# Key selection cut into short passes between the dense units, and a third dense head in half of the tiles

## The diff under test

In the tiles with at most 8 key blocks 3 heads are dense and 5 gathered; in the others it stays 2 and 6. A dense unit of such a tile has one table row group of 3 x 128 columns instead of two of 2 x 128, so there are 32 units of 384 columns instead of 16 of 512, and 16 table loads of 384 KB instead of 8 of 512 KB. The selection of a tile is given out in 39 short passes (41 with three dense heads) instead of 11 longer steps, and the passes are placed evenly between the dense units of a slot. The buffers of row numbers and weights go from two to three; some scratch buffers share memory.

```diff
-DENSE = 2
-GATHER = HEADS - DENSE
-UJ = CH // (DENSE * P)
-UNITS = 32 // UJ
+DENSE = 3
+LONG = 8
+VALUES = 0.5
+KEYS = 0.6
+SCALE = 0.6
...
+def dense_heads(t):
+    return DENSE if extent(t) <= LONG else DENSE - 1
+def gather_heads(t):
+    return HEADS - dense_heads(t)
+def rows_a_unit(t):
+    return CH // (dense_heads(t) * P)
+def units(t):
+    return 32 // rows_a_unit(t)
...
     def choosing(self, t):
-        steps = [("similar", t), ("halves", t, 0), ("halves", t, 1), ("candidates", t)]
-        steps += [("choose", t, k) for k in range(4)]
-        steps += [("less", t), ("weigh", t), ("rows", t, 0), ("rows", t, 1)]
-        if DENSE:
-            steps += [("ranks", t)]
-        return steps
+        steps = [("similar", t)]
+        steps += [("halves", t, piece, part) for piece in range(2) for part in range(5)]
+        steps += [("candidates", t, part) for part in range(3)]
+        steps += [("choose", t, part) for part in range(5)]
+        steps += [("less", t), ("weigh", t)]
+        steps += [("rows", t, half, part) for half in range(2) for part in range(3)]
+        return steps + [("ranks", t, part) for part in range(1 + 2 * dense_heads(t))]
...
-            half = (len(units[n]) + 1) // 2
-            block(units[n][:half])
-            out += beside[n]
+            steps = [((2 * k + 1) / (2 * len(held[n])), 0, at) for k, at in enumerate(held[n])]
+            steps += [((2 * k + 1) / (2 * len(beside[n])), 1, step) for k, step in enumerate(beside[n])]
+            steps.sort(key=lambda one: one[0:2])
...
             if n > 0:
-                out += [("values", n - 1)]
+                own.append((VALUES, [("values", n - 1)]))
             if n + 1 < len(self.slots):
-                out += [("keys", n + 1)]
+                own.append((KEYS, [("keys", n + 1)]))
             if ahead is not None:
-                out += [("scale", ahead, 0)]
-            block(units[n][half:])
+                own.append((SCALE, [("scale", ahead, 0)]))
+            for x, kind, step in steps:
+                while own and own[0][0] <= x:
+                    out += own.pop(0)[1]
+                if kind == 0:
+                    unit(step)
+                else:
+                    out.append(step)
...
-    row = [sb(f"row{k}", [P, GATHER, TOPK], U32, c) for k in range(2)]
-    mixw = [sb(f"mixw{k}", [P, HEADS, TOPK], F32, c) for k in range(2)]
+    row = [sb(f"row{k}", [P, HEADS, TOPK], U32, c) for k in range(3)]
+    mixw = [sb(f"mixw{k}", [P, HEADS, TOPK], F32, c) for k in range(3)]
```

More of the change, by code:

```diff
@@ L1015, in __init__ @@
         self.late = self.steps()
-        self.wide, self.narrow, self.part, self.unit = {}, {}, {}, {}
+        self.wide, self.narrow, self.part, self.unit, self.chunk = {}, {}, {}, {}, {}
+        self.chunks = []
         nw = nn = npart = 0
@@ L1039, in heads @@
     def heads(self, t):
-        dense, rest = list(range(GATHER, HEADS)), list(range(GATHER))
-        if t < 2 or not dense:
+        dense, rest = list(range(gather_heads(t), HEADS)), list(range(gather_heads(t)))
+        if t < 2:
             return rest + dense
@@ L1044, in heads, with gathers, units @@
         for k, hd in enumerate(dense):
-            out += rest[k * GATHER // DENSE:(k + 1) * GATHER // DENSE] + [hd]
+            out += rest[-(-k * len(rest) // len(dense)):-(-(k + 1) * len(rest) // len(dense))] + [hd]
         return out
     def first_dense(self, t):
-        return self.number[t, GATHER] if DENSE else t * HEADS + HEADS - 1
+        return self.number[t, gather_heads(t)]
     def choosing(self, t):
-        steps = [("similar", t), ("halves", t, 0), ("halves", t, 1), ("candidates", t)]
-        steps += [("choose", t, k) for k in range(4)]
-        steps += [("less", t), ("weigh", t), ("rows", t, 0), ("rows", t, 1)]
-        if DENSE:
-            steps += [("ranks", t)]
-        return steps
+        steps = [("similar", t)]
[5 more added lines that the diff above has]
+        return steps + [("ranks", t, part) for part in range(1 + 2 * dense_heads(t))]
+    def gathers(self, t):
+        return sum(gather_heads(k) for k in range(t + 1))
+    def units(self, t):
+        return sum(units(k) for k in range(t + 1))
     def steps(self):
         beside = {n: [] for n in range(-1, len(self.slots))}
-        units = {n: [] for n in range(-1, len(self.slots))}
+        held = {n: [] for n in range(-1, len(self.slots))}
         closing = {n: [] for n in range(-1, len(self.slots))}
@@ L1065, in steps @@
             at = self.first_dense(t)
+            last = max(at - 2, t * HEADS + 1)
             begin = max(free_units, at - 10)
[L1067 to L1072, removed]
+            free_units = last
+            for k in range(units(t)):
+                held[begin + k * (last - begin) // units(t)].append((t, k))
+            closing[last].append(("gained", t))
+            beside[begin - 1] += [("turned", t), ("split", t)]
             if t > 0:
@@ L1085, in steps, with unit @@
         pending, summing = [], []
[L1087 to L1092, removed]
+        def unit(at):
+            if len(pending) == 2:
+                out.append(("gain", *pending.pop(0)))
+            out.append(("spread", *at))
+            pending.append(at)
         for n, (t, hd) in enumerate(self.slots):
             if closing[n]:
-                out += [("gain", *unit) for unit in pending] + closing[n]
+                out += [("gain", *at) for at in pending] + closing[n]
                 pending.clear()
@@ L1166, in memory @@
     place = sb("place", [P, NC], U16, c)
-    placei = sb("placei", [P, NC], I32, c)
     placefew = sb("placefew", [P, NFEW], U16, c)
     candfew = sb("candfew", [P, HEADS, NFEW], U16, c)
-    HH = GATHER // 2
+    HH = 3
     few, many = HH * TOPK // 2 * NFEW, HH * TOPK // 2 * NC
-    found = sb("found", [P, max(few + many, 2 * NK * TOPK if DENSE else 0)], U16, c)
+    found = sb("found", [P, max(few + many, 2 * NK * TOPK)], U16, c)
     hitfew = found[:, 0:few].rearrange("p (h k n) -> p h k n", k=TOPK // 2, n=NFEW)
@@ new lines, in memory @@
+    row = [sb(f"row{k}", [P, HEADS, TOPK], U32, c) for k in range(3)]
+    mixw = [sb(f"mixw{k}", [P, HEADS, TOPK], F32, c) for k in range(3)]
+    XW = DENSE * P
+    sel = sb("sel", [P, 32, P], BF16, c)
+    less = sb("less", [P, DENSE, 2, NK], F32, c)
+    ranked = sb("ranked", [P, DENSE, 2, NK], F32, c)
+    lessT = sb("lessT", [P, XW], F32, c)
+    part = [[sb(f"part{k}{m}", [P, XW], BF16, c) for m in range(4)] for k in range(2)]
+    grown = [sb(f"grown{k}", [P, CH], F32, c) for k in range(2)]
@@ new lines, in memory @@
+    TW = 8 * W
+    homes = [xn[:, :, :].rearrange("p t d -> p (t d)")[:, k * TW:(k + 1) * TW] for k in range(2)] + [
+        sb(f"tab{k}", [P, TW], F32, c)[:, :] for k in range(2, TR)]
+    kd = sb("kd", [P, DENSE, D], F32, c)
+    step32 = sb("step32", [P, NK, TOPK], U16, c)
+    left = found[:, 0:2 * HEADS * NK].bitcast(F32).rearrange("p (m k) -> p m k", k=NK)
+    cleft = found[:, 0:2 * HEADS * NC].bitcast(F32).rearrange("p (m n) -> p m n", n=NC)
+    differ = found[:, 0:2 * NK * TOPK].rearrange("p (a k r) -> p a k r", a=2, r=TOPK)
@@ L1198, in memory @@
+    nearest = sb("nearest", [P, 2, NK], F32, c)
+    zed = sb("zed", [P, DENSE, 2, TOPK], U16, c)
+    count = sb("count", [P, DENSE, TOPK], F32, c)
+    chosen = sb("chosen", [P, DENSE, NC], F32, c)
+    down = sb("down", [P, DENSE, TOPK], F32, c)
     S = ps("S", [P, N], F32, c)
@@ L1267, in tokens, with table @@
         return xT[0:D, t * P:(t + 1) * P]
+    def table(n):
+        t = plan.chunks[n][0]
+        i, w = dense_heads(t), 2 * rows_a_unit(t) * W
+        return homes[n % TR][:, 0:i * w].rearrange("p (i w) -> p i w", i=i)
     def pool_program(pool, turns):
@@ L1281, in sync_program @@
         for step, *at in plan.late:
-            if step == "spread" and at[1] % UNITS_A_CHUNK == 0:
+            if step == "spread" and at[1] % 2 == 0:
                 t, k = at
-                n = t * 8 + k // UNITS_A_CHUNK
+                n = plan.chunk[t, k]
                 if n >= TR:
-                    sp.wait_ge(s_gain, (n - TR + 1) * UNITS_A_CHUNK)
+                    sp.wait_ge(s_gain, plan.chunks[n - TR][2] + 2)
+                nj = 2 * rows_a_unit(t)
                 whole = A["memory"].rearrange("(h p j) w -> p h j w", h=HEADS, p=P)
-                j = n % 8 * 4
-                sp.dma_start(tab[n % TR][:, :, :], whole[:, GATHER:HEADS, j:j + 4, :].rearrange("p h j w -> p h (j w)")
-                             ).then_inc(s_tab[n % TR], 16)
+                sp.dma_start(table(n), whole[:, gather_heads(t):HEADS, k // 2 * nj:(k // 2 + 1) * nj, :].rearrange(
+                    "p h j w -> p h (j w)")).then_inc(s_tab[n % TR], 16)
             elif step == "projected":
@@ L1321, in tensor_program @@
                     bank = narrow(v + k)
-                    for m in range(DENSE):
+                    for m in range(dense_heads(t)):
```

(117 more changed lines are left out.)

218 lines of the change are left out of this document (72 added, 146 removed).

## What the kernel has to compute

```python
def _L1_ffn_ref(x, Wq_pk, pk_keys, Wq, keys_table, values_table, Wo):
    q = (x @ Wq).reshape(b, n, HEADS, DIM) * DIM ** (-0.5)
    # _pk: two top-16 of 64 similarities, then the top-16 of their 256 sums, softmax
    kv_scores, indices = _pk(x, Wq_pk, pk_keys)
    ind = indices + offsets[None, None, :, None]
    k = jnp.einsum('bnhk,bnhkd->bnhd', kv_scores, keys_table[ind])
    v = jnp.einsum('bnhk,bnhkd->bnhd', kv_scores, values_table[ind])
    sim = jnp.where(causal, jnp.einsum('bihd,bjhd->bhij', q, k), neg)
    out = jnp.einsum('bhij,bjhd->bhid', jax.nn.softmax(sim, axis=-1), v)
    return out.transpose(0, 2, 1, 3).reshape(b, n, HEADS * DIM) @ Wo
```

## Where the time went without the edit

| | before |
|---|---|
| median of 3 runs | 4928.31 us (4920.35 to 4937.35) |
| the profiled execution | 4902.93 us, span 4901.2 us |
| PE busy | 3615.3 us (74%) |
| VectorE (DVE) busy | 3244.7 us (66%) |
| GpSimd (POOL) busy | 3100.7 us (63%) |
| ScalarE (ACT) busy | 2392.2 us (49%) |
| chain that ended last | POOL 34%, DVE 16%, PE 13%, issue 12%, ACT 5% |

### One profiled run, no edit

The page is one execution under the profiler, slowest core; times in us unless marked ns, Lnnn a source line. Parts: engine busy times, 40 slices in busy tenths (PEclk is TensorE's granted clock), DMA queues, the critical chain, the costliest instruction groups (busy, mean ns, idle before and its releaser), DMA issues.

```text
span 4901.2 us, 66980 instructions
## 1 busy us (share of the span) xinstructions
PE 3615.3 (74%) x20748; PEld 2718.3 (55%) x20748; DVE 3244.7 (66%) x10177; ACT 2392.2 (49%) x6337; POOL 3100.7 (63%) x3194
## 2 busy tenths in 40 slices
PE   2996443756677677888888886666677778888898
PEld 1774332545455555666666665444555556666676
DVE  3555136287776777777777777766667777777753
ACT  2443120334454455555556655444445555555665
POOL 2000223477777777777777777777777777777774
PEclk9997665877767778888889997667777888888998
DMA  3000010133343334443433333334433434333331
GB/s 35 0 0 11 31 9 5 37 93 92 88 91 87 87 87 87 87 87 87 87 83 87 85 80 91 87 88 87 87 87 87 90 84 87 87 88 87 87 88 38
DMA packets 184031, 351.74 MB, mean 72 GB/s; under 512 B 64016, under 2 KB 66704, under 8 KB 183568
## 3 DMA queue, kind: packets, MB, share of 16 engines
q0 software_dynamic: 101376, 204.68, 22.9%
q1 hardware_dynamic: 82320, 143.05, 9.4%
HBM read 342.19 MB, written 5.31 MB: 71 GB/s over the span
## 4 chain that ended last, share of the span: by engine, by line
POOL 34%; DVE 16%; PE 13%; issue 12%; ACT 5%; DMA 0%; POOLq 0%; ACTq 0%; DVEq 0%
POOL rowbuf L1276 34%; DVE acc L1704 4%; PE S L1386 3%; ACT rowbuf L1493 3%; PE mix L1412 3%; PE dense L1355 3%; DVE grown L1697 1%; DVE nearest L1661 1%; DVE row L1639 1%; DVE found L1630 1%; PE tp L1404 1%; DVE topi L1572 1%; DVE left L1557 1%; DVE topi L1559 1%; DVE found L1659 1%
## 5 line engine op out<-in xcount | busy, mean ns | idle before, releaser
L1276 POOL DMA_INDIRECT rowbuf<-in_memory,row x3072 | 2964.9, 965 | 1083.5 <-issue 929.1
L1493 ACT ACTIVATE rowbuf<-rowbuf,mixw 128x128 f32<-128x128 f32 x3072 | 936.3, 391 | 217.8 <-DMA rowbuf<-in_memory,row 215.9
L1386 PE MATMUL S<-keys,qt 64*128 64x512 f32 (+3 forms) x1280 | 638.1, 623 | 255.3 <-DVE grown L1697 252.7
L1704 DVE TENSOR_REDUCE acc<-rowbuf 128x128 f32<-128x2048 f32 x192 | 701.6, 3654 | 162.4 <-ACT rowbuf L1493 161.8
L1355 PE MATMUL dense<-xn,grown 128*128 128x128 f32 x4096 | 691.9, 324 | 86.2 <-DVE grown L1697 86.2
L1697 DVE SCALAR_TENSOR_TENSOR grown<-S,grown 128x512 f32<-128x512 f32 x512 | 348.5, 682 | 576.9 <-ACT grown L1474 576.4
L1412 PE MATMUL mix<-vals,probT 128*128 128x64 f32 x4352 | 617.9, 293 | 121.3 <-ACT probT L1523 120.3
L1412 PEld LDWEIGHTS mix<-vals,probT 128*128 128x128 f32 x4352 | 575.5, 208 | 189.5 <-ACT probT L1523 189.5
L1355 PEld LDWEIGHTS dense<-xn,grown 128*128 128x128 f32 x4096 | 628.0, 234 | 94.3 <-DVE grown L1697 88.9
L1337 PE MATMUL S<-part,sel 128*128 128x256 bf16 x1024 | 335.9, 328 | 319.2 <-DVE grown L1697 313.0
L1474 ACT ACTIVATE grown<-S 128x512 f32<-128x512 f32 x512 | 301.2, 588 | 524.7 <-PE S L1341 523.9
(11 more groups left out here) (298 smaller groups left out, 5074.7 us busy)
## 6 DMA issues: line engine op xcount, KB each, us to landing
xn<-in_memory SPq DMA_DIRECT2D x256, 512.0 KB
rowbuf<-in_memory,row POOLq DMA_INDIRECT x3072
slots_in<-xT SPq DMA_DIRECT2D x2, 640.0 KB, 13.9
xe<-slots_in SPq DMA_DIRECT2D x2, 640.0 KB, 4.8
slots_out<-ye SPq DMA_DIRECT2D x8, 160.0 KB, 1.8
w<-in_L_ffn_w SPq DMA_DIRECT2D x2, 512.0 KB, 6.4
out<-h SPq DMA_DIRECT2D x32, 32.0 KB
shear<-line SPq DMA_DIRECT2D x1, 576.0 KB, 22.5
```

The lines of the kernel that those rows point to most:

```text
L1276: pool.indirect_dma_start(rowbuf[g % RING][:, m, :], None, A["memory"], bass.IndirectOffsetOnAxis(ap=row[t % 2][:, hd, m:m + 1], axis=0)). ...
L1386: last = nc.tensor.matmul(S[:, o:o + k1 - k0], q, keys[side(hd), hd // 2, k0:k1], start=True, stop=True, skip_group_check=True)
L1493: last = nc.scalar.activation(rows, rows, ACT.Copy, scale=mixw[t % 2][:, hd, m:m + 1])
L1704: nc.vector.tensor_reduce(acc[g % AHEAD][:, :], rowbuf[g % RING][:, :, :].rearrange("p m w -> p w m"), AX.X, ALU.add).then_inc(s_acc, 1)
```

## Timing with the edit

New time over old: 0.9494, so faster.

| | before | after |
|---|---|---|
| median | 4924.33 us (4914.69 to 4937.35, 4 runs) | 4680.66 us (4669.41 to 4685.1, 4 runs) |
| profiled execution | 4902.93 us, span 4901.2 us | 4684.17 us, span 4682.4 us |
| PE busy | 3615.3 us | 3715.0 us |
| DVE busy | 3244.7 us | 3213.6 us |
| POOL busy | 3100.7 us | 2889.3 us |

The ratio is 0.9494, with a 95% interval of 0.9473 to 0.9515: the kernel is 244 us faster.

The account below looks back on a forecast made before the run. GpSimd's issue of gathers, 1.27 us each, was taken to bound the kernel; 17 us saved in each of 16 light tiles, 272 us, less some 10 us for the first tile, made 4928 - 262 = 4666 us, range 4595 to 4780.

Parts of the forecast that it names:

- GpSimd sets the pace, and 256 gathers less are worth at most 325 us: Memory part, light and heavy tiles: GpSimd's gather issue bounds it; 256 gathers less at 1.27 us save 325 us at most.
- One reading: Before the change, where PE was 86% busy at clock 0.91: GpSimd was said to keep its pace still.
- Short passes alone ... buy nothing while GpSimd sets the pace: Selection passes between dense units: they shorten PE's waits, but alone were to gain nothing while GpSimd bounds the kernel.
- way to the other side: Light tiles: 32 small units in fixed order and twice the table loads stretch them to 126 us, about 4990 us; slower 0.05.
- its sum: Whole kernel: 17 us saved in each of 16 light tiles, 272 us, less some 10 us: 4928 - 262 = 4666 us.
- The busy times: Light tile of 102 us: VectorE about 90 us, PE 103 to 112 us at the old clock or 90 to 98 us at 0.91.
- the higher clock: PE in light tiles: a clock of 0.91, as seen where PE was busier, against 0.73 to 0.76 there before.
- 105 us a light tile on average: All 16 light tiles: few blocks nearly reach 102 us, 5 to 8 blocks fall short; 17 us saved in each.

Follow-up runs that it names:

- run 21: Not a run number: the words are "a run 21 us under the median", the profiled execution of the unchanged kernel before, 4902.93 us.

## Afterwards

### Why the prediction was right in its time and missed half of the cause

The main cause of the 244 us: GpSimd's issue of 16 row gathers a head (1.27 us each) set the pace of nearly every tile, 122 us, and the change takes 16 of 96 gathers away in each light tile (one with at most 8 key blocks). That pays only because the change also lifts a second limit just under it, the order in which VectorE takes the masks of the dense units and the selection of the next tile. Each part alone gains nothing: the short passes alone ran at 1.0005 of before, the third dense head with the long selection steps in their old place at 1.0023, both together at 0.9494.

**GpSimd sets the pace, and 256 gathers less are worth at most 325 us: right.** GpSimd waited 89.1 us for a buffer before. With the short passes alone, which left it its 3072 gathers, it waited 48.2 us, and nothing was gained. In the kernel after it still sets the pace: in seven light tiles it waited 4.5 us for a buffer. The time from the first gather to the last fell from 3982 us to 3728 us, by 254 us. The other 71 of the 325 us went so: 26 us to waits for a buffer (89.1 to 115.4 us), 8 us to a wait for row numbers (0.3 to 8.5 us), and about 37 us to longer gathers (965 to 978 ns, x 2816). One reading was loose: where PE was 86% busy GpSimd did not quite keep its pace, with 383 gathers in 500 us against 392 and 394 elsewhere; the last two tiles of the first sequence took 128 and 131 us.

**"Short passes alone ... buy nothing while GpSimd sets the pace": right, but the prediction gave them no part in the shorter tile either.** It asked only whether the busy time of VectorE (90 us) and of PE (90 to 98 us) fits into 102 us. That their order of steps might not let them finish in it stood only in its way to the other side, and nothing in its sum says what prevents that. This is the step that failed. A light tile is a loop: PE spreads a unit, ScalarE takes the exponential, VectorE masks it, PE multiplies it with the table, and at most two units are under way. When VectorE is in a long selection step, PE waits, and then VectorE waits for PE. With the third dense head and the 13 long steps the kernel took 4939.36 us; 312 of the 325 us of issue came back as waiting for a buffer. With 240 gathers taken out of the kernel before and nothing added, only 142 of 304 us were gained, and a light tile took 111 us (part of which may be the uneven load of a head that fetches one row). With the third dense head on top it took 115 to 118 us in the three orders that kept either the long steps or the passes in one block, with the same work and nearly the same busy times. With short passes between the units it took 104.3 us. A sign was to be seen in the kernel before: in its light tiles PE stood idle behind the mask for 84.3 us of 450 us. So the forecast came out because the change brings the order of steps that its sum needs. The sum gives no reason for it, and in this the forecast was lucky.

**The busy times: somewhat high, for the reason given.** PE was put at 90 to 98 us a light tile at the higher clock and had 86.3 at 0.89. VectorE was put at 90 us and had 84.3: the masks grew about as forecast (from 10.9 to 16.4 us a tile), but the short passes, put at nothing, took some 3 us off. With them alone VectorE was busy 82.6 us a tile against 85.5 before, and with the third dense head and the long steps 87.5 us.

**105 us a light tile on average: right for twelve of sixteen.** From a tile's first gather to the next tile's first, the eight light tiles of the second sequence took 105.2 us on average and the fifth to eighth of the first 103.5 us. The first four tiles missed: they went from 554 to 513 us, so they saved 40 us where the prediction had 58.

**The strongest way to the other side** was that 32 small units in fixed order, and twice as many table loads, stretch a light tile past 122 us, for 4990 us. It named the right mechanism with too high a price for a tile, and did not say what keeps it off. Where the selection keeps its long steps, or its passes stand in one block, the loop does hold the tile, at 115 to 118 us. Its other half, the table loads, did not show: in seven light tiles PE waited 0.6 us for one.

**The end of the kernel.** From the last gather to the end the trace of before shows 51 us and that of after 90 us. The windows, before first:

```profile
4850.00:4901.00 51.00, 40.71 (x239) 31.66 (x238) 11.82 (x18) 24.82 (x51) 0.94 (x1) 0.86 0.02 4
```

```profile
4592.00:4682.00 90.00, 84.65 (x294) 62.82 (x293) 17.90 (x24) 35.12 (x76) 1.32 (x2) 0.50 0.01 3
```

Two things differ. PE had 294 matmuls left behind the last gather instead of 239, the attention of one head more, and it was granted half its clock for all of the 90 us, against 0.86. At 0.86 its 84.65 us of work would be some 49 us, an estimate from these rows. Whether the change has a part in this is open. The short passes alone ended like it (0.52 over 92 us), and so did the third dense head with its long steps (0.50 over 89 us), while with its passes in blocks it ended in 61 us at 0.70. The trace of before is the only one as short as 51 us, and it was taken from a run 21 us under the median. The runs of before spread over 4898.7 to 4948.66 us, and a tail of 51 to 90 us would be most of that; no other run of before has a trace to show it.

### What to carry to other kernels

When one engine sets the pace, take its load away by itself (here: skip the fetches, which gained 142 us of 304) before putting new work in its place. What does not come back points to the next limit, which busy times need not show: look for waits of several us that an engine has behind another's long steps. When engines with fixed instruction orders hand small units round in a ring, cut the filler work to short pieces and put them between the units (here the longest pause of PE in seven light tiles fell from 10.7 to 2.9 us); here cutting without interleaving, and interleaving without cutting, gained nothing.

### What the runs showed of the hardware

**Gathers get longer beside VectorE operations with two inputs in SBUF.** A gather instruction on GpSimd mostly takes 0.944 us. In the kernel before, 189 of 3072 took over 1.1 us, and all 189 overlapped a TENSOR_TENSOR of VectorE with both inputs in SBUF (mean 1.063 us for the 550 that overlapped any TENSOR_TENSOR, 0.944 us for the 2522 that did not). After, the means are 1.121 and 0.944 us. In all eight traces together 1340 gathers took over 1.1 us, and every one overlapped such a TENSOR_TENSOR; of the 18565 that overlapped none, none took over 1.06 us. One case, GpSimd and then VectorE of the kernel before:

```profile
3107.29 0.94 POOL L1276 DMA_INDIRECT rowbuf<-in_memory,row  x1 [0.31 <-issue]
3108.54 1.00 POOL L1276 DMA_INDIRECT rowbuf<-in_memory,row  x1 [0.30 <-issue]
3109.84 1.29 POOL L1276 DMA_INDIRECT rowbuf<-in_memory,row  x1 [0.30 <-issue]
3111.44 0.95 POOL L1276 DMA_INDIRECT rowbuf<-in_memory,row  x1 [0.30 <-issue]
```

```profile
3109.98 0.22 DVE L1584 TENSOR_TENSOR cand<-top 128x64 f32<-128x64 f32 x1
3110.12 0.20 DVE L1584 TENSOR_TENSOR candi<-key 128x48 uint16<-128x48 f32 x1
3110.35 0.80 DVE L1590 COPY candfew<-candi 128x48 uint16<-128x48 uint16 x8
```

Gathers that overlapped the largest TENSOR_TENSOR of the selection, which compares the places of the chosen candidates, had a mean of 1.25 us. Those beside the masks of the dense units, one of whose inputs lies in PSUM, or beside a TENSOR_REDUCE, and beside no TENSOR_TENSOR, had 0.944 us. The Trainium skill, "SBUF — State Buffer", "Who interferes with whom", says that VectorE and GpSimd share a pair of ports, and that a VectorE instruction with two SBUF inputs contends with a GpSimd instruction that reads SBUF. The traces agree with that for the gathers, which take their row numbers from SBUF. No run here changed the operands to test it. In the kernel before and in that after it costs the engine that sets the pace 67 us and 97 us, counted as the time over 0.944 us; why it grew is open, and with the short passes alone the mean of a gather had grown as well (from 965 to 975 ns), with the third dense head and long steps it had not (965 ns).

**The clock fell while PE was busy.** In the kernel after the granted clock fell towards the end: 1.00 over 60 us in which PE was busy 96% of the time, 0.78 over the next 60 us (89%), 0.66 over the next 32 us (93%), and 0.50, half its clock (1.2 of 2.4 GHz), over the last 90 us (94%). The Trainium skill, "TensorE: Matmul & The Clock Gate", "What's actually happening", says that the default is the low clock and that activity releases it. The light tiles agree (0.74 before and 0.89 after, as PE's idle share fell from 29% to 17%), the end of the kernel does not; here the measurement decides, and what lowers the clock there is open.
